# An attention stage with its row pass 30 steps ahead and its value products in lumps of four heads

## The edit

Row and column steps now have one common count c from -30 to 143, and the row step is c + 30: 30 steps ahead instead of 24. Row scores, the transposed maxima, the sums and the spreads share a ring of three banks (5, 6, 7) in the order in which TensorE fills them; column scores have a ring of three half-step banks (2, 3, 4), and ScalarE takes the exponential of each half (384 columns) on its own. The maxima of a group are transposed by six full 128-column transposes, copied to SBUF once and put in place by four DMAs. The value products of four steps are issued together in every fourth step. The projections use five banks instead of six.

```diff
+STEPS = 24 * B * AG
+LEAD = 30
-SUM_STEP, SPREAD_STEP = 2, 14
+SUM_STEP, SPREAD_STEP = 7, 12
+def max_step(c):
+    r = c + LEAD
+    return r // 24 - 1 if r % 24 == 1 and 24 < r <= STEPS + 1 else None
+def score_slots():
+    slot = {}
+    for c in range(-LEAD, STEPS):
+        r, G = c + LEAD, c // 24 - 1
+        for half in range(2 if r < STEPS else 0):
+            slot["row", r, half] = len(slot)
+        if max_step(c) is not None:
+            slot["max", max_step(c)] = len(slot)
+        if G >= 0 and c % 24 == SUM_STEP:
+            slot["sum", G] = len(slot)
+        if G >= 0 and c % 24 in (SPREAD_STEP, SPREAD_STEP + 1):
+            slot["spread", G, c % 24 - SPREAD_STEP] = len(slot)
...
-        mxp = sb("mxp", [P, 24, 4], BF16)
+        mxp = sb("mxp", [P, 24, 32], BF16)
+        maxrow = sb("maxrow", [P, S], BF16)
...
+            def load_maxima(G):
+                k = slot["max", G]
+                sp.wait_ge(row_free[k % 3], k // 3 + 1)
+                for s in range(4):
+                    load(stackQ[SK:SK + 3, G % 3, s], maxrow[32 * s:32 * s + 3], ld_max)
...
             def max_rows(G):
-                for s in range(4):
-                    dve.wait_ge(m_T, 4 * G + s + 1)
-                    v.tensor_copy(stackQ[SK:SK + 3, G % 3, s], ps[SK:SK + 3, MAX_BANK[s]].bitcast(BF16)[:, 0:S]).then_inc(m_sb, 1)
+                k = slot["max", G]
+                dve.wait_ge(m_T, G + 1)
+                if G >= 1:
+                    dve.wait_ge(ld_max, 64 * G)
+                v.tensor_copy(maxrow[:], ps[:, 5 + k % 3].bitcast(BF16)[:, 0:S]).then_inc(row_free[k % 3], 1)
...
+            for u in range(STEPS):
+                if u >= NPB:
+                    act.wait_ge(pv_done, (u - NPB) // 4 + 1)
+                for half in range(2):
+                    act.wait_ge(st_ps, 2 * u + half + 1)
+                    sc_.activation(pbuf[:, u % NPB, half * HALF:(half + 1) * HALF], ps[:, 2 + (2 * u + half) % 3, 0:HALF],
+                                   ACT.Exp).then_inc(p_sb, 1)
+                if u >= 24 and u % 24 == 3:
+                    values_out(u // 24 - 1)
+                if u >= 24 and u % 24 in (SPREAD_STEP + 1, SPREAD_STEP + 2):
+                    spread(u // 24 - 1, u % 24 - SPREAD_STEP - 1)
...
+            def bank_for(k):
+                if k >= 3:
+                    pe.wait_ge(row_free[k % 3], k // 3)
+                return 5 + k % 3
...
+            for c in range(-LEAD, STEPS):
+                r = c + LEAD
+                if c == 0:
+                    pe.wait_ge(qkv_sb, 36)
+                for half in range(2):
+                    if c >= 0:
+                        column_scores(c, half)
+                    if r < STEPS:
+                        row_scores(r, half)
+                if r < 18:
+                    project(18 + r)
+                if max_step(c) is not None:
+                    max_rows(max_step(c))
+                if c >= 24 and c % 24 == SUM_STEP:
+                    sums(c // 24 - 1)
+                if c >= 24 and c % 24 in (SPREAD_STEP, SPREAD_STEP + 1):
+                    spread(c // 24 - 1, c % 24 - SPREAD_STEP)
+                if c >= 4 and c % 4 == 2:
+                    for half in range(2):
+                        values(c // 4 - 1, half)
+            for half in range(2):
+                values(STEPS // 4 - 1, half)
             sums(B * AG - 1)
```

More of the change, by code:

```diff
@@ L53 @@
 NPB = 8
-MAX_BANK = (6, 7, 4, 5)
-SUM_STEP, SPREAD_STEP = 2, 14
+STEPS = 24 * B * AG
+LEAD = 30
+SUM_STEP, SPREAD_STEP = 7, 12
 NEG = -1.0e30
@@ L80, in ln_chunks @@
     return (2, 0, 1) if k == 0 else (0, 1, 2)
+def max_step(c):
[13 more added lines that the diff above has]
+            slot["spread", G, c % 24 - SPREAD_STEP] = len(slot)
+    for name in (("sum", B * AG - 1), ("spread", B * AG - 1, 0), ("spread", B * AG - 1, 1)):
+        slot[name] = len(slot)
+    return slot
 def build(nc, a, out):
@@ L254, in build @@
         mxr = sb("mxr", [P, 24])
-        mxp = sb("mxp", [P, 24, 4], BF16)
+        mxp = sb("mxp", [P, 24, 32], BF16)
+        maxrow = sb("maxrow", [P, S], BF16)
+        slot = score_slots()
         split_rows = nc.dram_tensor("split_rows", [B * AG, 2, 3, P, S], BF16, kind="Internal").ap()
@@ L312, in build @@
         pv_done = sem("pv_done")
-        qkv_ps, qkv_sb, s_ps, s_max, m_T, m_sb, m_parts, st_ps, p_sb, o_sb, r_ps, r_sb, r_inv, r_wide, rT_ps, o_n, pr_ps, h_att = map(
-            sem, "qkv_ps qkv_sb s_ps s_max m_T m_sb m_parts st_ps p_sb o_sb r_ps r_sb r_inv r_wide rT_ps o_n pr_ps h_att".split())
+        qkv_ps, qkv_sb, s_ps, m_T, m_parts, st_ps, p_sb, o_sb, r_ps, r_wide, rT_ps, o_n, pr_ps, h_att = map(
+            sem, "qkv_ps qkv_sb s_ps m_T m_parts st_ps p_sb o_sb r_ps r_wide rT_ps o_n pr_ps h_att".split())
+        row_free = [sem(f"row_free_{i}") for i in range(3)]
+        ld_max = sem("ld_max")
         part1, part2, part3, ones_k = map(sem, "part1 part2 part3 ones_k".split())
@@ L442, in load_stacks @@
                 if G >= 3:
-                    sp.wait_ge(st_ps, 24 * (G - 2))
+                    sp.wait_ge(st_ps, 48 * (G - 2))
                 for w, stack in enumerate((stackQ, stackK)):
@@ L447, in load_stacks @@
                              split_rows[G, w, pair[w]].rearrange("(s r) n -> r s n", s=4)[0:AD], ld_stack[G % 3])
+            def load_maxima(G):
[3 more added lines that the diff above has]
+                    load(stackQ[SK:SK + 3, G % 3, s], maxrow[32 * s:32 * s + 3], ld_max)
             for G in range(B * AG):
                 store_split(G)
-                if G >= 1:
+                if 1 <= G < 4:
                     load_stacks(G - 1)
-            load_stacks(B * AG - 1)
-            sp.wait_ge(st_ps, 24 * B * AG)
+            load_maxima(0)
+            load_maxima(1)
+            for G in range(3, B * AG):
+                load_stacks(G)
+                load_maxima(G - 1)
+            load_maxima(B * AG - 1)
+            sp.wait_ge(st_ps, 2 * STEPS)
             for k in range(2):
@@ L565, in _ @@
                     for G in range(B * AG):
-                        pool.wait_ge(r_inv, G + 1)
+                        k = slot["sum", G]
+                        pool.wait_ge(row_free[k % 3], k // 3 + 1)
                         if G >= 1:
@@ L572, in _ @@
                         w = oT[:, G % AG, (G // AG) * S:(G // AG + 1) * S]
-                        pool.wait_ge(r_sb, 2 * (G + 1))
+                        for half in range(2):
+                            k = slot["spread", G, half]
+                            pool.wait_ge(row_free[k % 3], k // 3 + 1)
                         g.tensor_tensor(w, w, rec, ALU.mult).then_inc(o_n, 1)
@@ L958, in _ @@
             normalise(2, 2)
+            v.memset(mxp[:], 0.0)
             v.tensor_copy(identb[:], ident[:]).then_inc(masks, 1)
@@ L972, in projected @@
                         dve.wait_ge(part3, n - 2)
-                    v.scalar_tensor_tensor(out=rest[:, n % 3], in0=ps[:, item % 6, 0:HALF],
+                    v.scalar_tensor_tensor(out=rest[:, n % 3], in0=ps[:, item % 5, 0:HALF],
                                            scalar=(1.0 if n % 2 else qscale[:, n // 4 % AG:n // 4 % AG + 1]),
@@ L977, in projected @@
                     dve.wait_ge(qkv_ps, item + 1)
-                    v.tensor_copy(va[:, b * TB + n - 12], ps[:, item % 6, 0:384]).then_inc(qkv_sb, 1)
+                    v.tensor_copy(va[:, b * TB + n - 12], ps[:, item % 5, 0:384]).then_inc(qkv_sb, 1)
             def invert(G):
+                k = slot["sum", G]
                 dve.wait_ge(r_ps, G + 1)
@@ L983, in invert, with row_max, max_parts @@
                     dve.wait_ge(r_wide, G - 1)
[L984 to L998, removed]
+                v.reciprocal(rinv[:, G % 2], ps[:, 5 + k % 3, 0:24]).then_inc(row_free[k % 3], 1)
+            def row_max(r, half):
+                k = slot["row", r, half]
+                dve.wait_ge(s_ps, 2 * r + half + 1)
+                v.tensor_reduce(mxh[:, r % 24, half:half + 1], ps[:, 5 + k % 3, 0:HALF], AX.X,
+                                ALU.max).then_inc(row_free[k % 3], 1)
+            def max_parts(G):
+                for half in range(2):
+                    k = slot["row", 24 * G + 23, half]
+                    dve.wait_ge(row_free[k % 3], k // 3 + 1)
                 link(v.tensor_tensor(mxv[:], mxh[:, :, 0], mxh[:, :, 1], ALU.max))
@@ L1006, in max_rows @@
             def max_rows(G):
-                for s in range(4):
-                    dve.wait_ge(m_T, 4 * G + s + 1)
-                    v.tensor_copy(stackQ[SK:SK + 3, G % 3, s], ps[SK:SK + 3, MAX_BANK[s]].bitcast(BF16)[:, 0:S]).then_inc(m_sb, 1)
+                k = slot["max", G]
[3 more added lines that the diff above has]
+                v.tensor_copy(maxrow[:], ps[:, 5 + k % 3].bitcast(BF16)[:, 0:S]).then_inc(row_free[k % 3], 1)
             for item in range(18):
                 projected(item)
[L1013 to L1019, removed]
```

(124 more changed lines are left out.)

## What the kernel has to compute

```python
def attention(x, w_qkv, b_qkv, scale, w_proj, b_proj):    # x: (2, 768, 192)
    qkv = (x @ w_qkv + b_qkv).reshape(b, n, 3, 12, 16)
    q, k, v = qkv[:, :, 0], qkv[:, :, 1], qkv[:, :, 2]
    attn = einsum('bihd,bjhd->bhij', q, k) * scale[None, :, None, None]
    # no token but the first may see itself
    mask = zeros((n, n), bool).at[1:, 1:].set(eye(n - 1, dtype=bool))
    attn = softmax(where(mask, -inf, attn), axis=-1)
    out = einsum('bhij,bjhd->bihd', attn, v).reshape(b, n, 192)
    return out @ w_proj + b_proj
```

## The kernel as it stood

| what | value |
| --- | --- |
| median time | 1109.58 us |
| profiled execution: its own time, its span | 1112.08 us, 1110.2 us |
| granted TensorE clock, mean | 0.887 |
| TensorE / VectorE / ScalarE busy | 944.3 / 519.4 / 303.3 us |
| row reduction, L994 | 288 of 556 ns |
| exponential of a whole step, L1225 | 144 of 810 ns |
| another ScalarE activation of 128x384 f32 out of PSUM, L1254 | 48 of 491 ns |
| last sums of the attention inverted | at 813.4 us of the span |

### Profiler output for the unedited kernel

How to read it: one execution, slowest core, us unless ns; L and a number is a source line. 1 busy time by engine, 2 the same in 40 slices (tenths; PEclk the granted TensorE clock), 3 DMA queues, 4 the chain that set the end, 5 groups by cost and what they waited for, 6 DMA issues and landing times.

```text
span 1110.2 us, 15221 instructions
## 1 busy us (share of the span) xinstructions
PE 944.3 (85%) x5646; PEld 643.8 (58%) x5647; DVE 519.4 (47%) x1222; ACT 303.3 (27%) x558; POOL 250.1 (23%) x246
## 2 busy tenths in 40 slices
PE   1676997995999999878689999999989937999994
PEld 1154665674777777554344554554462436999993
DVE  4988166120111111554478767767156991222221
ACT  0000443210222222223206445445623101112110
POOL 7761001053000000543200000000021202544532
PEclk9965698698999999888779899899899877999997
DMA  8400920011111110317900420300017002766651
GB/s 189 150 3 27 299 60 1 1 50 50 37 35 32 35 35 25 106 41 164 164 3 2 87 44 1 44 2 1 1 33 249 0 1 71 216 187 209 214 162 16
DMA packets 76277, 84.57 MB, mean 76 GB/s; under 512 B 12017, under 2 KB 67490, under 8 KB 76216
## 3 DMA queue, kind: packets, MB, share of 16 engines
q1 hardware_dynamic: 66616, 71.04, 23.6%
q0 software_dynamic: 9600, 12.69, 5.0%
HBM read 63.06 MB, written 20.64 MB: 75 GB/s over the span
## 4 chain that ended last, share of the span: by engine, by line
PE 62%; DVE 14%; POOL 10%; issue 5%; DMA 4%; ACT 2%; SPq 1%; DVEq 0%; ACTq 0%; POOLq 0%
PE ps L1534 10%; PE ps L1719 6%; PE ps L1449 5%; PE ps L1569 5%; PE ps L1736 5%; PE ps L1430 4%; PE ps L1431 4%; PE ps L1726 3%; POOL arena L519 3%; POOL arena L513 2%; DVE tidx L1038 2%; DVE tval L1037 2%; POOL sorted_x L544 2%; DVE arena L1040 2%; PE ps L1440 2%
## 5 line engine op out<-in xcount | busy, mean ns | idle before, releaser
L994 DVE TENSOR_REDUCE mxh<-ps 128x1 f32<-128x384 f32 x288 | 156.0, 556 | 45.6 <-PE ps L1537 26.5
L1534 PE MATMUL ps<-arena 96*128 96x384 bf16 (+1 forms) x576 | 153.8, 356 | 18.1 <-DVE mxh L994 11.3
L1225 ACT ACTIVATE arena<-ps 128x768 f32<-128x768 f32 x144 | 116.6, 810 | 106.0 <-PE ps L1534 76.1
L1534 PEld LDWEIGHTS ps<-arena 96*128 96x128 bf16 (+1 forms) x576 | 51.6, 104 | 94.5 <-DVE mxh L994 43.8
L924 DVE COPY arena<-ps 128x768 f32<-128x768 f32 x31 | 29.7, 958 | 160.3 <-PE ps L1440 160.3
L1569 PE MATMUL ps<-arena 128*32 128x192 f32 x1152 | 75.3, 346 | 0.6 <-ACT arena L1225 0.5
L1719 PE MATMUL ps<-arena 128*128 128x192 f32 x384 | 67.5, 334 | 1.3 <-ACT arena L1248 1.3
L609 POOL DMA_INDIRECT out<-arena,slot_id x32 | 46.1, 1441 | 97.9 <-DVE arena L1075 90.5
L1066 DVE TENSOR_TENSOR arena<-arena,ps 128x384 f32<-128x384 f32 x48 | 26.6, 554 | 87.7 <-ACT arena L1254 84.8
L1537 PE MATMUL ps<-negd,identb 128*128 128x128 bf16 x288 | 67.3, 234 | 0.0
L553 POOL DMA_INDIRECT arena<-sorted_y,slots x24 | 23.1, 961 | 196.4 <-DMA sorted_y<-arena 189.5
(11 more groups left out here) (306 smaller groups left out, 1571.4 us busy)
## 6 DMA issues: line engine op xcount, KB each, us to landing
arena<-in_expert_head SPq DMA_DIRECT2D x16, 768.0 KB, 4.4
arena<-in_expert_down SPq DMA_DIRECT2D x16, 576.0 KB, 7.2
split_rows<-arena SPq DMA_DIRECT2D x24, 288.0 KB, 4.7
arena<-split_rows SPq DMA_DIRECT2D x72, 96.0 KB, 4.2
arena<-in_expert_tail SPq DMA_DIRECT2D x16, 384.0 KB, 5.1
arena<-in_down SPq DMA_DIRECT2D x9, 576.0 KB
arena<-in_up SPq DMA_DIRECT2D x9, 384.0 KB
sorted_x<-zero SPq DMA_DIRECT2D x1, 2976.0 KB, 14.7
```

The source lines that it names most:

```text
L994: v.tensor_reduce(mxh[:, n, w % 2:w % 2 + 1], ps[:, 6 + w % 2, 0:HALF], AX.X, ALU.max).then_inc(s_max, 1)
L1225: sc_.activation(pbuf[:, u % NPB].rearrange("p (a b) -> p a b", a=2), ps[:, bank:bank + 2, 0:HALF], ACT.Exp).then_inc(p_sb, 1)
L1534: last = mm(o, x[0:rows, G % 3, s, i * P:(i + 1) * P], y[0:rows, G % 3, s, half * HALF:(half + 1) * HALF], start=True, stop=not diag)
```

## Measured

The edit saved 3.3% of the run time.

The kernel after takes 1073.72 us (median, 1072.07 to 1074.91); the kernel before took 1109.77 us beside it. The ratio is 0.9673, 95% interval 0.9647 to 0.97: 36 us faster. The profiled execution has a span of 1073.2 us.

What follows compares the result with a forecast made beforehand. TensorE was taken to bound the attention stage; 201 us of column steps become 171 (-30), with +3 at the end, about -27 us, giving 1082 us, range 1066 to 1098.

Steps and rivals of the forecast that it cites:

- TensorE sets the pace, at 1.34 us a step: Attention stage, middle steps: TensorE repeats every 1.34 us, about 0.88 us for scores and 0.46 us for eight value matmuls.
- Four steps with a lump would take 4 x 0.88 + 1.51 = 5.0 us: Attention middle steps: four steps' scores plus 32 value matmuls issued together take 5.0 us, 1.26 us a step.
- The seam would shrink from 9 us to 4 us: Between groups of 24 steps: most of the 9 us goes; sums, spreads and transposes stay at 4 us.
- half a microsecond of low clock: Each group: half a microsecond added for what is left of the clock dip, making 34.5 us a group.
- 171 forecast: Column steps of the attention stage: 201 us for 120 become 7 + 4.75 x 34.5 = 171 us for 114.
- The clock as the way to the other side: TensorE waiting for VectorE every step could keep the clock low: 16 us more a group costs 38 us, giving 1121 us.
- Two ends would cost +3 us: End of the attention stage: the last 30 column-only steps, paced by ScalarE, plus finishing take 36 us against 33 before.
- the 7 us for six row steps: Start of the attention stage: columns start six row steps later, costing 7 us.
- VectorE, "with three banks ahead", would not starve: Attention middle steps: the lump gives 1.26 us a step unless VectorE starves it; VectorE alone needs some 29 us a group.

## Review

### Why the prediction was nearly right, and which terms it mis-sized

The prediction was 1082 us (1066 to 1098); measured were 1073.7. It had the direction, the place and the range, and was short by 8 us of 36.

**The main cause of the outcome.** TensorE sets the pace of the attention stage, and it got less to do and a full clock. It did not wait less: from the first maxima to the last sums it was busy for 224.0 of 234.2 us before and for 187.1 of 199.4 us after, so it stood still for 10.2 and for 12.3 us. The clock gave some 12 us: before, there were 24 transposes, waits of 0.2 to 0.6 us and sums at each seam between two groups of four heads, and behind it the granted clock was at half for 6.8 us; 37 us at half clock in the stage became 12, and half of the difference is time won. Shorter steps gave some 17 us (1.19 us instead of 1.34 in 114 steps), and six transposes instead of 24 gave 1 us in each of six groups.

Three things hold this up, and they do not add. The early maxima (a lead of 30 steps): with a lead of 26 and all else as after the kernel took 1108.1 us, 34 us more, as TensorE then waits 4.7 us a seam for the DMA of the maxima and the clock falls there. The third bank for row scores: with two banks and all else as after it took 1107.8 us, 34 us too. The lump, 32 value matmuls together in every fourth step: with eight a step instead it took 1091.0 us, 17 us. Take away either of the first two and nothing of the gain is left, though the others stay; the lump alone in the old kernel gained nothing (ratio 1.0022, 0.9997 to 1.0046).

**TensorE sets the pace, at 1.34 us a step.** Right. Where the values were spread again the step went back to 1.34 us with three banks and with two.

**Four steps with a lump would take 4 x 0.88 + 1.51 = 5.0 us.** Mis-sized: they take 4.77 us. The 0.88 us for the scores of a step were read where value matmuls follow in every step. Where none follows, a step's scores take 0.77 to 0.79 us, and 0.99 right ahead of the lump, so a part of the 0.88 is the price of the change to value matmuls, paid once in four steps with the lump. From the start of a lump to the next score matmul 1.43 us pass, so 3.34 us are left for four steps of scores, 0.83 us each. That is 0.06 us in each of 24 steps, 1.4 us a group.

**The seam would shrink from 9 us to 4 us of sums, spreads and transposes plus half a microsecond of low clock.** The waits that it named first for the old seam were its small part, 0.28, 0.20 and 0.32 us at one seam; the low clock cost 3.4 us and the transposes 1.5. The 4 us were right: 32.7 - 24 x 1.19 = 4.1. The half microsecond was not there: the granted clock is 1.00 from 600 us on. With the term above, a group takes 32.7 us, not 34.5; over the stretch from the first maxima to the last, columns of 4.75 groups, that is the missing 9 us (162.1 us measured, 171 forecast, 200.9 before).

**The clock as the way to the other side.** The price was right in kind: put back by a wait of 4.7 us a seam, with a lead of 26 steps, the drop of the clock cost about 15 us. The forecast feared that TensorE would wait for VectorE in every step. That did not come about: in the kernel after TensorE waited for VectorE once between 600 and 740 us, 0.2 us, and for ScalarE 4.8 us in all, at most 0.9 us at a time, with the clock at full. So no run shows what waits in every step would do. By the Trainium skill, page "TensorE: Matmul & The Clock Gate", section "The HAM clock gate", the slow clock is the default and activity releases it; the traces agree in that half clock, 0.50, follows the stops of 4.7 us and full clock returns under dense matmuls. In the kernel before, the clock fell at each seam with no wait over 0.6 us there.

**Two ends would cost +3 us.** Nearly: from the last maxima to the last sums it takes 37.2 us instead of 33.3, +3.9. But the reason was wrong and the number luck. ScalarE was to pace the last 30 steps with two exponentials of about 0.49 us each; it was busy for only 25.6 of the 37.2 us. It takes eight of them in 3.17 us when they stand ready, 0.79 us a step, and then waits 1.1 us for scores behind the next lump:

```profile
763.83 3.17 ACT L1279 ACTIVATE arena<-ps 128x384 f32<-128x384 f32 x8 [0.35 <-PE ps L1590]
768.11 3.17 ACT L1279 ACTIVATE arena<-ps 128x384 f32<-128x384 f32 x8 [1.10 <-PE ps L1590]
```

Four steps take 4.28 us, 1.07 a step where 1.05 was forecast. With eight value matmuls a step instead of the lump the whole end took 35.4 us. At the other end the 7 us for six row steps were right (162.1 - 4.75 x 32.7 = 6.8), and the stage, unforecast, began 1.3 us earlier.

**VectorE, "with three banks ahead", would not starve.** It stood as a condition and proved to be the change's other half. On two banks four undisturbed steps with a lump take 5.4 to 5.6 us, and the banks that sums and spreads take for a while make TensorE wait for ScalarE's and VectorE's copies. The Trainium skill, page "TensorEngine Tiling (Array Packing)", section "PSUM Bottleneck", warns that emptying PSUM may become the bottleneck once TensorE's packed matmuls are fast. The trace agrees for the ring of two banks, where TensorE waits 8.1 us for the copies of the spreads with eight value matmuls a step. On three banks its waits for these copies are 3.5 us.

What stays open: the way of the maxima (six transposes, one copy and four DMAs) was never put back alone, so its 1 us a group is read from durations. The exponential in halves (498 ns twice instead of 810 ns once) was never run alone either, and it pays for the third row bank, since it lets columns do with three banks instead of four. Nor was it tried whether the low clock behind the old seam came from its short waits, the transposes or the sums; the runs show it after a long wait alone and, on two banks, after the sums with a wait of 0.35 us ahead of them.

### What to carry to other kernels

Before timing one part of a pipeline's rework alone, ask which bank or wait will take up its gain: here a lump of matmuls, a longer lead and a third bank gave 36 us together, and the old kernel with the lump gave none. A long stop of the densest engine costs twice, once as a wait and once as a low clock behind it, and the low clock can come without a long stop, as in the kernel before. So look at every seam in the windows view and add half of the microseconds that it shows at 0.50. And where transposes, sums or spreads borrow a buffer from a ring, count that ring in the steps where they do so, not in the smooth ones.

### What the runs showed of the hardware

- A copy out of PSUM of 3 partitions x 768 bf16 took 557 ns (four a group before), one of 128 partitions x 768 bf16 took 550 ns (one a group after): the same time for all four heads as for one.
- With a lead of 26 steps the clock was still read as 1.00 for the first 4 us of a stop of 4.7 us; it fell in the last half microsecond of one stop and at the end of another, and then was at half for 3.4 to 6.8 us.
- TensorE needn't stand still for long. With two banks and eight value matmuls a step it waited 0.35 us, was busy in all of 672 to 674 us with the sums, f32 matmuls of four columns each, and ran at 0.60 and 0.54 in the four microseconds behind them. The sums alone do not do it: in the kernel after the same sums ran with no wait ahead of them and the clock stayed at 1.00. Nor do that wait and the sums together always: with two banks and lumps they ran at 672.09 us and the clock stayed at 1.00. What decides is open.
- ScalarE's exponential of 128x384 took 498 ns and of 128x768 810 ns, but eight of the small ones in a row took 3.17 us, 0.40 us each: they overlap, so two durations overstate what halving costs.
